# Second pass of a graph and state-space kernel: y kept transposed, two heads side by side in TensorE, one strip moved

## The diff under test

The skip product leaves TensorE and becomes part of VectorE's read of y; y comes out of PSUM with heads and channels on the partitions, so that it needs no turn, and z is projected in the same layout. The state lies on 128 partitions, two heads above one another; the matmuls of two heads are given to the two column halves of the array by `tile_position`. The growth exp(A_cum) is put on C before the state product instead of on the result after it, for which TensorE lays it out, ScalarE takes its exponential and VectorE multiplies. C is computed twice by ScalarE, once for each half. The sum of squares is taken by TensorE with a column of ones. Of the strips 9 to 11, strip 11 now follows the scores of the first chunk, and strip 12 the outputs of the first chunk. The diff, cut:

```diff
-        zs = wide[:, 0:2].rearrange("p a (b d) -> p (a b) d", b=2)
+        zs = wide[:, 0:2]
         xs = [wide[:, 2 + k] for k in range(2)]
         bs = wide[0:DS, 4]
-        cs = wide[0:DS, 5]
+        cs, cs_twice = wide[0:DS, 5], wide[:, 5]
...
-        y_t = [sb(f"y_t{i}", [P, DI]) for i in range(2)]
+        grown = [sb(f"grown{i}", [P, 2, P]) for i in range(2)]
...
-        state = [sb(f"state{i}", [DS, DI]) for i in range(2)]
+        state = [sb(f"state{i}", [P, 2, HD]) for i in range(2)]
+        dend = sb("dend", [P, C, 2])
...
+                wait(pe, p1["ec"], n)
+                wait(pe, p1["zs"], 2 * a + 2)
+                for k in range(2):
+                    for e in range(2):
+                        h = c * NH + 2 * k + e
+                        ins = mm(b7[DS * e:DS * (e + 1), k * P:(k + 1) * P], pick[:, h:h + 1].broadcast_to([P, HD]), rows[:],
+                                 tile_position=(0, DS * e))
+                ins.then_inc(p1["ec_ps"], 1)
+
                 wait(pe, p1["m"], n)
                 wait(pe, p1["dec"], a + 1)
-                wait(pe, p1["dece"], 2 * a + 2)
+                wait(pe, p1["dece"], 3 * a + 3)
                 mm(b2[:, 0:P], bs[:, cc], cs[:, cc]).then_inc(p1["gt_ps"], 1)
...
             def chunk_outputs(a, c):
@@ -583,39 +593,52 @@
                 cc = slice(c * P, (c + 1) * P)
 
                 wait(pe, p1["xdd"], n + 1)
-                wait(pe, p1["st"], n)
-                mm(b3[0:DS, 0:DI], xt[i][:, DI:DI + DS], xdd[i][:]).then_inc(p1["st_ps"], 1)
-
-                wait(pe, p1["y"], n)
-                wait(pe, p1["zs"], 2 * a + 2)
-                for k in range(2):
-                    mm(b6[:, k * P:(k + 1) * P], xs[k][:, cc], skip_d[:, k, :], start=k == 0, stop=False,
-                       skip_group_check=True)
+                wait(pe, p1["st"], 2 * n)
+                added = xdd[i][:].rearrange("p (k e d) -> p e k d", k=2, e=2)
+                for e in range(2):
+                    ins = mm(b3[DS * e:DS * (e + 1), 0:2 * HD].rearrange("p (k d) -> p k d", k=2), xt[i][:, DI:DI + DS], added[:, e],
+                             tile_position=(0, DS * e))
+                ins.then_inc(p1["st_ps"], 1)
+
+                wait(pe, p1["y"], 2 * n)
                 wait(pe, p1["m"], n + 1)
                 wait(pe, p1["xdt"], n + 1)
-                for h in range(NH):
-                    mm(b6[:, h * HD:(h + 1) * HD], decay[i][:, h, :], xdt[i][:, h * HD:(h + 1) * HD],
-                       start=False, stop=False, skip_group_check=True)
-                mm(b6[:, DI:2 * DI], cs[:, cc], state[i][:], start=False, stop=True, skip_group_check=True).then_inc(p1["y_ps"], 1)
-
-            def chunk_turn(a, c):
-                n = C * a + c
-                wait(pe, p1["y2"], n + 1)
-                wait(pe, p1["yT"], n)
                 for k in range(2):
-                    ins = nc.tensor.transpose(b7[:, k * P:(k + 1) * P], y2[c % 2][:, k * P:(k + 1) * P], ident)
-                ins.then_inc(p1["yT_ps"], 1)
+                    for e in range(2):
+                        h = 2 * k + e
+                        if h == NH - 1:
+                            wait(pe, p1["cx"], n + 1)
+                        mm(b6[DS * e:DS * (e + 1), k * P:(k + 1) * P], xdt[i][:, h * HD:(h + 1) * HD], decay[i][:, h, :],
+                           start=k == 0, stop=False, skip_group_check=True, tile_position=(0, DS * e))
+                for k in range(2):
+                    for e in range(2):
+                        half = slice(DS * e, DS * (e + 1))
+                        ins = mm(b6[half, k * P:(k + 1) * P], state[i][half, k, :], grown[i][half, k, :], start=False, stop=k == 1,
+                                 skip_group_check=True, tile_position=(DS * e, DS * e))
+                ins.then_inc(p1["y_ps"], 1)
 
             def chunk_project(b, a, c):
                 n = C * a + c
-                wait(pe, p1["yT"], n + 1)
+                i = c % 2
+                wait(pe, p1["y2"], n + 1)
                 wait(pe, p1["x2"], n - 1)
                 if c % 2:
                     wait(pe, p1["m"], C * b)
                 bk = (tr_ps, b2)[c % 2]
                 for k in range(2):
-                    ins = mm(bk[:, 0:D], y_t[c % 2][:, k * P:(k + 1) * P], w_ol[:, k, :], start=(k == 0), stop=(k == 1))
+                    ins = mm(bk[:, 0:D], y2[i][:, k * P:(k + 1) * P], w_ol[:, k, :], start=(k == 0), stop=(k == 1))
                 ins.then_inc(p1["o_ps"], 1)
+
+            def chunk_squares(b, a, c):
+                n = C * a + c
+                i = c % 2
+                wait(pe, p1["ssq"], n + 1)
+                wait(pe, p1["xT"], C * b)
+                wait(pe, p1["rv"], n)
+                for k in range(2):
+                    ins = mm(b4[:, DI + 2 * DS + c:DI + 2 * DS + c + 1], y[i][:, k * P:(k + 1) * P], pc("ones", 0, 1),
+                             start=(k == 0), stop=(k == 1))
+                ins.then_inc(p1["ss_ps"], 1)
...
-                    wait(pe, p1["y"], C * a)
+                    wait(pe, p1["y"], 2 * C * a)
                     wait(pe, p1["x1"], C * b)
-                    for c in range(C):
-                        zp = (b6, b7)[c // 2][:, c % 2 * DI:(c % 2 + 1) * DI]
-                        t = slice(c * P, (c + 1) * P)
-                        mm(zp, xt16[:, 0, t], w16[:, 0, 0:DI], start=True, stop=False)
-                        mm(zp, xt16[:, 0, t], w16[:, 1, 0:DI], start=False, stop=False)
-                        ins = mm(zp, xt16[:, 1, t], w16[:, 0, 0:DI], start=False, stop=True)
-                        if c % 2:
-                            ins.then_inc(p1["zp_ps"], 1)
+                    for k, bk in enumerate((b6, b7)):
+                        w = slice(k * P, (k + 1) * P)
+                        mm(bk[:], w16[:, 0, w], xt16[:, 0], start=True, stop=False)
+                        mm(bk[:], w16[:, 1, w], xt16[:, 0], start=False, stop=False)
+                        mm(bk[:], w16[:, 0, w], xt16[:, 1], start=False, stop=True).then_inc(p1["zp_ps"], 1)
...
-                fill(9, 12)
+                fill(9, 11)
                 if before:
                     chunk_scores(a, 0)
-                fill(12, 13)
+                fill(11, 12)
                 if before:
                     chunk_scores(a, 1)
                     chunk_outputs(a, 0)
+                fill(12, 13)
+                if before:
                     chunk_scores(a, 2)
                     chunk_outputs(a, 1)
-                    chunk_turn(a, 0)
                     chunk_scores(a, 3)
+                    chunk_project(b, a, 0)
+                    chunk_squares(b, a, 0)
                     chunk_outputs(a, 2)
-                    chunk_turn(a, 1)
-                    chunk_project(b, a, 0)
+                    chunk_project(b, a, 1)
+                    chunk_squares(b, a, 1)
                     chunk_outputs(a, 3)
-                    chunk_turn(a, 2)
-                    chunk_project(b, a, 1)
                 fill(13, 14)
                 if before:
-                    chunk_turn(a, 3)
-                    if seam:
-                        chunk_project(b, a, 2)
+                    chunk_project(b, a, 2)
+                    chunk_squares(b, a, 2)
                 if not seam:
                     fill(14, G)
                 if before:
-                    if not seam:
-                        chunk_project(b, a, 2)
                     chunk_project(b, a, 3)
+                    chunk_squares(b, a, 3)
                 if seam:
                     fill(14, G)
 
...
-                    A(zs[:, 2 * k:2 * k + 2, :].rearrange("p c d -> p (c d)"), bk[:], ACT.Silu).then_inc(p1["zs"], 1)
+                    A(zs[:, k], bk[:], ACT.Silu).then_inc(p1["zs"], 1)
...
+                A(cs_twice[DS:2 * DS], conv[2][DS:2 * DS, 1, :], ACT.Silu, bias=cb[DS:2 * DS, :]).then_inc(p1["act"], 1)
...
-                A(dece[:, 1:3].rearrange("p k n -> p (k n)"), b2[:, CH:3 * CH], ACT.Exp).then_inc(p1["dece"], 1)
+                for e in range(2):
+                    half = slice(DS * e, DS * (e + 1))
+                    ends = b2[half, 2 * CH:3 * CH].rearrange("p (c k e) -> p c k e", c=C, k=2)[:, :, :, e]
+                    A(dend[half], ends, ACT.Exp).then_inc(p1["dece"], 1)
                 A(dece[:, 0], dec[:], ACT.Exp).then_inc(p1["dece"], 1)
...
+                        wait(act, p1["ec_ps"], n + 1)
+                        A(grown[i][:].rearrange("p k l -> p (k l)"), b7[:, 0:DI], ACT.Exp).then_inc(p1["ec"], 1)
                     if step >= 2:
                         c, n, i = step - 2, C * a + step - 2, step % 2
                         wait(act, p1["y2"], n + 1)
-                        wait(act, p1["ssq"], n)
-                        wait(act, p1["o_ps"], n - 1)
-                        A(y_t[i][:], y2[i][:], ACT.Square, accum_out=ssq[:, c:c + 1]).then_inc(p1["ssq"], 1)
-                        wait(act, p1["yT_ps"], n + 1)
```

(89 more changed lines are left out.)

## What the kernel has to compute

```python
zxbcdt = x @ W_in
z, xBC, dt = jnp.split(zxbcdt, [D_INNER, D_INNER + CONV_DIM], axis=-1)
...
A_cum = jnp.cumsum(dA, axis=-1)
Lmat = jnp.exp(segsum(dA))
xdt = xh * dtc[..., None]
Y_diag = jnp.einsum('bcln,bcsn,bhcls,bcshp->bclhp', Cc, Bc, Lmat, xdt)
decay_states = jnp.exp(A_cum[..., -1:] - A_cum)
states = jnp.einsum('bcln,bhcl,bclhp->bchpn', Bc, decay_states, xdt)
chunk_decay = jnp.exp(A_cum[..., -1])

def step(h, inp):
    s, d = inp
    return (h * d[..., None, None] + s, h)
...
Y_off = jnp.einsum('bcln,bchpn,bhcl->bclhp', Cc, prevs, jnp.exp(A_cum))
Y = (Y_diag + Y_off + xh * D[:, None]).reshape(Bsz, L, D_INNER)
Y = Y * jax.nn.silu(z)
Y = Y * jax.lax.rsqrt(jnp.mean(Y * Y, axis=-1, keepdims=True) + EPS) * norm_w
out = Y @ W_out
return out @ W_lin + b_lin
```

## The kernel as it stood

| | |
|---|---|
| median of three runs | 1038.61 us (1038.54 to 1041.38) |
| profiled execution, its own time | 1039.32 us |
| its span in the profile | 1037.5 us |
| granted TensorE clock, mean | 0.989 |
| busy: PE | 983.2 us (95%) |
| busy: DVE, ACT, POOL | 732.4, 602.9, 295.6 us |
| second pass, one iteration (start of z_t's transposes to the next) | 505.42 to 554.07 us |

### Its profile

How to read it: one execution, slowest core, us unless ns; L and a number is a source line. 1 busy time by engine, 2 the same in 40 slices (tenths; PEclk the granted TensorE clock), 3 DMA queues, 4 the chain that set the end, 5 groups by cost and what they waited for, 6 DMA issues and landing times.

```text
span 1037.5 us, 19809 instructions
## 1 busy us (share of the span) xinstructions
PE 983.2 (95%) x5862; PEld 530.7 (51%) x5862; DVE 732.4 (71%) x1684; ACT 602.9 (58%) x933; POOL 295.6 (28%) x363
## 2 busy tenths in 40 slices
PE   3989999999888999999999999989999999999997
PEld 1334444444344656565555656554555555555464
DVE  4887889887566696968787886665655746657366
ACT  4676777776536473737474654433764836638266
POOL 0433544433211535353534434150001010010100
PEclk9989999999998999999999999999999999999998
DMA  9999999999799495949576674817466474564400
GB/s 370 415 417 418 418 419 419 407 403 401 275 386 362 177 336 187 368 178 350 186 300 241 244 295 151 323 63 263 155 223 206 172 265 154 206 233 160 172 1 21
DMA packets 75561, 278.54 MB, mean 268 GB/s; under 512 B 8448, under 2 KB 8448, under 8 KB 75136
## 3 DMA queue, kind: packets, MB, share of 16 engines
q1 hardware_dynamic: 74304, 270.57, 68.4%
q10 hardware_dynamic: 576, 5.38, 1.3%
q0 software_dynamic: 640, 2.10, 0.5%
HBM read 208.80 MB, written 69.21 MB: 268 GB/s over the span
## 4 chain that ended last, share of the span: by engine, by line
PE 62%; DVE 11%; ACT 10%; issue 9%; DMA 5%; POOL 1%; DVEq 0%; SPq 0%; ACTq 0%; POOLq 0%
PE acc_ps L398 33%; PE b_ps L398 25%; DMA ring<-adj_dram 5%; ACT wide L1105 3%; ACT union L1103 3%; DVE x L1621 2%; DVE halves L335 2%; ACT union L1114 1%; PE tr_ps L398 1%; DVE union L1457 1%; PE b_ps L606 1%; ACT wide L1116 1%; DVE stats L1152 1%; PE tr_ps L429 1%; DVE x L1423 1%
## 5 line engine op out<-in xcount | busy, mean ns | idle before, releaser
L335 DVE TENSOR_TENSOR halves<-ring,halves 128x1024 f16<-128x1024 f32 x128 | 156.5, 1246 | 46.9 <-ACT halves L327 46.6
L398 PE MATMUL acc_ps<-ring,feat 128*128 128x512 f16 x768 | 181.7, 379 | 3.6 <-DVE feat L1405 2.7
L327 ACT ACTIVATE halves<-ring 128x1024 f16<-128x1024 f32 x128 | 131.6, 1052 | 54.7 <-DMA ring<-adj_dram 34.9
L398 PEld LDWEIGHTS acc_ps<-ring,feat 128*128 128x128 f16 x768 | 73.3, 99 | 87.1 <-issue 13.3
L261 POOL TENSOR_TENSOR spare<-neg_half 128x1 f32<-128x1 f32 x72 | 77.4, 1075 | 132.9 <-DVE deg L1272 79.0
L398 PE MATMUL acc_ps<-halves,feat 128*128 128x512 f16 x384 | 91.6, 390 | 17.4 <-DVE halves L335 16.6
L398 PE MATMUL acc_ps<-halves,sup 128*128 128x512 f16 x384 | 93.4, 388 | 6.2 <-DVE halves L335 6.0
L335 DVE TENSOR_TENSOR union<-ring,union 128x1024 f16<-128x1024 f32 x64 | 79.3, 1253 | 15.7 <-ACT union L327 15.6
L1686 POOL TENSOR_TENSOR rstd<-var,neg_half 128x4 f32<-128x4 f32 x24 | 31.8, 1327 | 200.8 <-DVE var L1160 200.8
L398 PE MATMUL acc_ps<-ring,sup 128*128 128x512 f16 x384 | 89.0, 379 | 0.0
L398 PE MATMUL acc_ps<-union,feat 128*128 128x512 f16 x384 | 88.3, 379 | 0.7 <-DVE union L335 0.7
(11 more groups left out here) (236 smaller groups left out, 1830.6 us busy)
## 6 DMA issues: line engine op xcount, KB each, us to landing
ring<-adj_dram SPq DMA_DIRECT2D x192, 512.0 KB, 9.4
ring<-saved_halves SPq DMA_DIRECT2D x192, 512.0 KB, 4.7
saved_halves<-halves SPq DMA_DIRECT2D x96, 512.0 KB, 7.3
saved_halves<-union SPq DMA_DIRECT2D x32, 512.0 KB, 9.7
side<-x_dram SPq DMA_DIRECT2D x4, 512.0 KB, 6.4
out_dram<-x POOLq DMA_DIRECT2D x8, 256.0 KB, 3.7
x<-x_dram ACTq DMA_DIRECT2D x1, 1792.0 KB, 14.6
par<-par_dram ACTq DMA_DIRECT2D x1, 1666.5 KB, 9.4
```

What stands on the lines that cost most here:

```text
L327: nc.scalar.activation(buffer(ph, q)[:, 0], ring[:, q % SLOTS], ACT.Copy).then_inc(hi_done, 1)
L335: dve.tensor_tensor(buffer(ph, q)[:, 1], ring[:, q % SLOTS], buffer(ph, q)[:, 0], ALU.subtract).then_inc(lo_done, 1)
L398: return nc.tensor.matmul(o, l, r, start=start, stop=stop, **k)
```

## Forecast, written ahead of the run

TensorE was taken to bound the second pass. Per block, 3.2 us saved in the chunks less 2.0 in front of the scores and 0.2 at the turn, some 9 us over eight blocks, gave 1030 us, range 1010 to 1046.

## Timing with the edit

New time over old: 1.0164, so slower.

| | before | after |
|---|---|---|
| median | 1039.95 us (4 runs, 1038.54 to 1041.38) | 1056.8 us (4 runs, 1053.53 to 1058.76) |
| ratio, 95% interval | | 1.0164 (1.0146 to 1.0181): slower |
| profiled execution, its span | 1039.32, 1037.5 us | 1055.98, 1054.2 us |
| granted TensorE clock, mean | 0.989 | 0.976 |
| PE busy | 983.2 us (95%) | 971.5 us (92%) |

What follows compares the result with a forecast made beforehand.

Steps and rivals of the forecast that it cites:

- That a chunk saves about 0.8 us of TensorE, 3.2 an iteration: Second pass, TensorE: 3.0 us a chunk removed, 24 side-by-side records about 1.75 and squares 0.47 added, leaving about 0.8.
- The strongest way to slower: Second-pass f32 matmuls do not overlap; chunks save nothing, strip and silu cost 2.2 us a block: about 1056 us; slower 0.25.
- That the strip taken from in front of the first scores, with the extra silu, costs 2.0 us there, and the turn of the iteration 0.2: Before the first scores TensorE waits for ScalarE, 2.0 us; at the block's turn the last chunk's norm costs 0.2.
- net some 1.0 to 1.2 us a block: Second pass, per block: chunk savings less front wait and turn leave 1.0 to 1.2 us, some 9 over eight.

## Afterwards

### Why the prediction was wrong

The forecast was 1030 us: a saving in TensorE, most of it lost to a wait in front of the scores. It came to 1056.8. The main cause: the shorter TensorE work was more than eaten by waits on other engines, in two places that could both be removed, and by a lower TensorE clock beside them. An iteration of the second pass, at full clock, took 49.0 us instead of 48.2, though TensorE was busy 3.0 us less in it, and four of six were 1.7 us longer again at a clock of 0.97. With both waits removed (on GpSimd the power for the norm one step later, and the moved strip of the adjacency back in front of the first scores) the same matmuls took 46.5 us an iteration and 1026.63 us in all, 13 us less than the kernel before.

**That a chunk saves about 0.8 us of TensorE, 3.2 an iteration: right.** Busy time per iteration at full clock fell from 47.47 to 44.46, by 3.0. Matmuls in f32 do overlap in the two halves of the array. The added state shows it: the same number of columns went through in 0.27 us instead of 0.58 (4 records of 128 columns instead of 2 of 256, each with weights of 64 columns). The decay product went from 0.94 to 0.54 us, which need not be overlap alone, as its weights also shrank from 128 columns to 64 and their eight loads from 0.97 to 0.47 us. The strongest way to slower that was named, that they do not overlap, did not happen; the time of 1056 us that it gave was met for another reason. The Trainium skill, "TensorEngine Tiling (Array Packing)", section "Theoretical Speedup", allows up to a factor of 2 where one side is 64 or less. The trace is near that, slightly above it, with 0.58/0.27 = 2.1 from start to start for the added state.

**That the strip taken from in front of the first scores, with the extra silu, costs 2.0 us there, and the turn of the iteration 0.2: right as a sum, split otherwise.** ScalarE needs from the start of an iteration to the end of the silus of x, which the first scores take in, 23.11 us instead of 22.46, the extra silu of 0.7. But TensorE waits only 1.44 us there, for it had lost 1.10 instead of 0.49 us already at the fourth strip. VectorE prepares that strip behind x of the last chunk, which now stands behind the squares, their mean (msq) and its power of -1/2. The two make 1.44 + 0.61 = 2.05 us. With the strip alone put back in front the wait fell to 0.15 us and the kernel took 1039.5 us.

**That the rest of the saving reaches the end, "net some 1.0 to 1.2 us a block": the step that failed.** It took TensorE as the bound all through the chunks and looked for new waits only in front of them and at the turn. With the squares on TensorE, their mean, msq, became an instruction of VectorE behind y of a later chunk, and the power on GpSimd, which needs msq, stood in front of the fourth chunk's scaled inputs, xdt and xdd. So the added state of the fourth chunk waited for a chain that began with TensorE's third chunk: about 1.3 us in each of eight iterations, 10.4 us in all. Another 0.23 us (a later chunk's squares waiting for msq) and 0.22 (the first scores waiting for ScalarE's decay exponentials, dece) came besides. So an iteration at full clock is not 1.0 us shorter but 0.8 longer: -3.0 + 2.05 + 1.77. With the power alone one step later the wait for xdd was gone and the kernel took 1036.65 us.

**The clock was not in the sum at all.** The second pass of the kernel before ran at a granted clock of 1.00 in all six iterations compared, and the forecast kept that. After, four of six had 0.97 and were 1.7 us longer. In each of the four one strip took 2.73 or 2.74 us instead of 1.47. In three of them it stood behind the wait in front of the first scores, in one behind the wait for xdd; one of each from TensorE's timeline in the changed kernel:

```profile
435.24 0.41 PE L560 MATMUL b_ps<-par,wide 128*128 128x128 f32 x2 [1.45 <-ACT wide L1053]
...
437.45 2.73 PE L398 MATMUL acc_ps<-ring,sup 128*128 128x512 f16 x6
...
504.56 0.44 PE L398 MATMUL b_ps<-union,xt 128*64 128x128 f32 x4 [1.32 <-POOL union L1808]
...
506.08 2.74 PE L398 MATMUL acc_ps<-halves,sup 128*128 128x512 f16 x6
508.62 0.88 PE L398 MATMUL tr_ps<-w_ol,y 128*128 128x128 f32 x4
```

The second of them follows a stretch in which TensorE was busy 3.02 of 4.50 us. From the end of its wait to 509.60 us (start and end, length, busy us of PE, granted clock, DMA share, GB/s):

```profile
504.56:509.60 5.04, 5.04 (x34) 0.66 0.00 0
```

A mean of 0.66 is 1.2 GHz for two thirds of it. The Trainium skill, "TensorE: Matmul & The Clock Gate", section "HAM oscillation — how this bites in real kernels", tells that waits between bursts of matmuls can bring the clock down, so that the next burst starts slow. The trace agrees as far as that all four half-clock strips stand behind waits, of 1.32 to 1.52 us.

With both waits four of six iterations had the drop; with the power one step later, so that only the wait in front of the scores was left, one of six; with the strip back in front, so that only the wait for xdd was left, none of six; with neither none. That is one profiled execution of each. Over all executions the mean clock was 0.976 to 0.982 with both waits, 0.983 to 0.991 with the wait in front of the scores alone, 0.976 to 0.990 with the wait for xdd alone, and 0.984 to 0.992 with neither. The thinner TensorE work alone does not explain the drops, as the kernel with neither wait has the same matmuls. But the waits are not the whole cause either: the kernel before, which lacks both, had one execution of 16 at 1055.87 us and a clock of 0.973. What makes the clock fall in one iteration and not in the next stays open. Of the 16.7 us by which the profiled execution grew, some 6.8 are the clock's in those four iterations; its part in the first iteration and in the seam, where half-clock work also followed the wait for xdd, was not separated.

Also not tried: the strip moved alone in the kernel before, and the extra silu taken from the front. The 0.61 us at the fourth strip are put down to the order on VectorE, but no experiment took them away.

### What to carry to other kernels

When work leaves the engine that bounds a stretch, write down the loop that the next unit then takes through the other engines in their program order, not only their busy times: a tiny instruction (a power over one column, 0.56 us) in front of what the bounding engine needs next can hold it up although its own result is wanted much later. Filler work belongs where the bounding engine would wait anyway; here another engine's chain set the start of the scores, and a strip taken from in front of it only exposed 1.4 us. And a sum of waits and savings can miss the clock: here half-clock stretches of 1.7 us came in four of six iterations with two waits in each, and in one or none of six with one of the waits removed; why is not shown.

### What was not expected of the hardware

- In a kernel whose TensorE waited 1.3 to 1.5 us at two places of each iteration, some 18 us apart, the granted clock fell to half for a few us in four of six equal iterations; the other two, with the same waits, kept 1.00. The time of a kernel goes with it: with the strip back and only the wait for xdd left, 1037.64 to 1038.93 us at clocks of 0.988 to 0.990, but 1046.43 to 1049.32 at 0.976 to 0.979.
- A sum over partitions as a matmul with one moving column cost nearly as much as one with 128: 4 f32 records with one column took 0.37 to 0.44 us from start to start, 4 with 128 columns (the projection) 0.44 where nothing waited; both load weights of 128 columns. The Trainium skill, "TensorEngine Tiling (Array Packing)", section "Instruction Overhead", says that a matmul of one column takes as long as one of some sixty. In these rows it takes nearly as long as one of 128.
